# Down products over three PSUM banks, a top-two in three parts, and row halves in turn for lone key scores

**Profiler page.** The page is one execution under the profiler, slowest core; times in us unless marked ns, Lnnn a source line. Parts: engine busy times, 40 slices in busy tenths (PEclk is TensorE's granted clock), DMA queues, the critical chain, the costliest instruction groups (busy, mean ns, idle before and its releaser), DMA issues.

```text
span 151.2 us, 3157 instructions
## 1 busy us (share of the span) xinstructions
PE 123.3 (81%) x1108; PEld 75.6 (50%) x1108; DVE 119.8 (79%) x303; ACT 80.3 (53%) x176; POOL 44.0 (29%) x85
## 2 busy tenths in 40 slices
PE   0199798646155999999998997999999996899962
PEld 0065487232011443443443543456787895788851
DVE  6533977779797989899999377564789998999973
ACT  3021822751030778888987678695455652655610
POOL 8260001007220122022021214244444562554530
PEclk9999999999855589999999999999999999999999
DMA  4999304846421751000000000000000000010001
GB/s 130 330 362 341 94 4 66 173 83 100 87 58 23 153 87 27 11 0 9 4 0 7 4 4 0 0 4 0 4 0 0 0 4 0 0 35 2 0 4 35
DMA packets 8255, 8.49 MB, mean 56 GB/s; under 512 B 808, under 2 KB 6320, under 8 KB 8240
## 3 DMA queue, kind: packets, MB, share of 16 engines
q1 hardware_dynamic: 7952, 7.47, 20.7%
q10 hardware_dynamic: 288, 0.82, 1.7%
HBM read 4.75 MB, written 0.26 MB: 33 GB/s over the span
## 4 chain that ended last, share of the span: by engine, by line
PE 50%; DVE 31%; issue 5%; ACT 5%; POOL 4%; DMA 2%; DVEq 0%; POOLq 0%; ACTq 0%
PE ps L1014 10%; PE ps L971 7%; PE ps L987 6%; PE ps L1029 5%; DVE m L748 5%; PE ps L1048 4%; PE ps L1032 4%; DVE big L729 4%; DVE big L710 3%; DVE xbo L740 3%; DMA xs<-x 2%; PE ps L859 2%; DVE xn L533 2%; ACT big L482 2%; DVE big L713 1%
## 5 line engine op out<-in xcount | busy, mean ns | idle before, releaser
L748 DVE TENSOR_REDUCE m<-ps 128x2 f32<-128x1024 f32 x32 | 38.1, 1222 | 3.5 <-PE ps L971 3.0
L457 ACT ACTIVATE pT<-ps 128x512 f32<-128x512 f32 x64 | 34.8, 598 | 7.8 <-PE ps L987 7.5
L313 POOL TENSOR_TENSOR big<-big 128x256 f32<-128x256 f32 x32 | 25.0, 781 | 33.4 <-DVE big L713 33.4
L971 PE MATMUL ps<-kst,qst 64*128 64x512 bf16 x64 | 20.4, 438 | 6.3 <-DVE m L748 5.2
L1029 PE MATMUL ps<-xnT,wexp 128*128 128x256 f32 x64 | 20.3, 398 | 1.7 <-DVE big L710 1.7
L987 PE MATMUL ps<-qst,kst 64*128 64x256 bf16 x128 | 20.8, 285 | 0.9 <-ACT pT L457 0.8
L1014 PE MATMUL ps<-pT,vaug 128*32 128x256 f32 x256 | 20.9, 399 | 0.0
L482 ACT ACTIVATE big<-ps,bup 128x256 f32<-128x256 f32 x32 | 15.0, 468 | 10.7 <-PE ps L1032 10.4
L486 ACT ACTIVATE big<-big 128x256 f32<-128x256 f32 x32 | 13.2, 414 | 11.7 <-DVE big L710 11.0
L1032 PE MATMUL ps<-xnT,wexp 128*128 128x256 f32 x64 | 19.0, 379 | 0.0
L1048 PE MATMUL ps<-wexp,big 128*128 128x128 f32 x128 | 17.2, 279 | 1.3 <-DVE xbo L740 1.3
(11 more groups left out here) (128 smaller groups left out, 146.5 us busy)
## 6 DMA issues: line engine op xcount, KB each, us to landing
wexp<-gu SPq DMA_DIRECT2D x1, 2048.0 KB, 11.3
kst<-kparts SPq DMA_DIRECT2D x16, 128.0 KB, 3.2
qst<-qparts SPq DMA_DIRECT2D x16, 64.0 KB, 2.4
ctx_sb<-ctxT ACTq DMA_DIRECT2D x1, 512.0 KB, 4.7
w<-pack SPq DMA_DIRECT2D x1, 412.0 KB, 5.5
w<-pack ACTq DMA_DIRECT2D x1, 290.0 KB, 3.4
xs<-x SPq DMA_DIRECT2D x2, 128.0 KB, 4.3
out<-xbo SPq DMA_DIRECT2D x2, 128.0 KB, 1.8
```

Source lines behind the costliest of these rows:

```text
L313: nc.gpsimd.tensor_tensor(gu3[:, n % 2, :], g1[:, n % 2, :], u3[:, n % 2, :], ALU.mult).then_inc(gu3_ready, 1)
L457: nc.scalar.activation(pT2[:, g % RING, 1 - k:4:2, :], psb(4 + k).rearrange("p (j q) -> p j q", j=2), ACT.Exp, scale=float(HD2) ** -0.5).t ...
L748: nc.vector.tensor_reduce(m2[:, qt, 2 * pair:2 * pair + 2], ps[:, s2_bank(g):s2_bank(g) + 2, :], AX.X, ALU.max, negate=True).then_inc(m2_r ...
L971: last = mm(psb(s2_bank(g) + s), qst[half, pair, b, qt * P:(qt + 1) * P], kst[half, pair, b * SK:(b + 1) * SK], start=True, stop=True)
```

**Timings so far.**

| | before |
|---|---|
| median of three runs | 153.17 us (152.77 to 153.98) |
| the profiled execution's own time | 153.06 us |
| its span | 151.2 us |
| TensorE matmul busy | 123.3 us (81%) |
| VectorE busy | 119.8 us (79%) |
| ScalarE busy | 80.3 us (53%) |
| GpSimd busy | 44.0 us (29%) |

**Task.**

```python
scores = jnp.einsum('bhqd,bhkd->bhqk', qh, kh) / jnp.sqrt(jnp.float32(d))   # d = 8
p = jax.nn.softmax(scores, axis=-1)
attn = jnp.einsum('bhqk,bhkd->bhqd', p, vh)
...
logits = flat @ router_weight.T + router_bias
scores = jax.nn.softmax(logits, axis=-1)
topk_w, topk_idx = jax.lax.top_k(scores, TOP_K)
gu = jnp.einsum('th,ehn->ten', flat, gate_up_proj) + gate_up_bias
gate = jnp.minimum(gu[..., :I], LIMIT)
up = jnp.clip(gu[..., I:], -LIMIT, LIMIT)
act = (up + 1.0) * gate * jax.nn.sigmoid(gate * ALPHA)
down = jnp.einsum('tei,eih->teh', act, down_proj) + down_bias
gathered = jnp.take_along_axis(down, topk_idx[:, :, None], axis=1)
out = (gathered * topk_w[:, :, None]).sum(axis=1)
```

**Patch.** Down products take banks 4, 5 and 6 in turn, so that each waits for the combine three before it. A table (DOWN_AT) gives the chunk ahead of which each down product stands: up to product 8 as before, then products 9 to 13 ahead of chunks 26 to 30, one each; two are left behind the last chunk instead of four. Combines follow the same table. The top-two of a batch is cut into three functions, called in three successive steps or chunks, and the turned weights and the bias move by one step or chunk. Key scores without row scores beside them wait for both banks at once and then make their four products with the row half changing from one to the next.

```diff
--- before.py
+++ after.py
@@ -207,7 +207,7 @@
 
         X1_STEP = 0
 
-        BACKGROUND = {4: ("xn2", 1), 5: ("q2", 1), 28: ("o2T", 0), 29: ("y2", 0), 32: ("xn3", 0), 33: ("router", 0), 36: ("cwT", 0), 37: ("bias", 0)}
+        BACKGROUND = {4: ("xn2", 1), 5: ("q2", 1), 28: ("o2T", 0), 29: ("y2", 0), 32: ("xn3", 0), 33: ("router", 0), 37: ("cwT", 0), 38: ("bias", 0)}
         Y2_STEP, ROUTER_STEP = (g for g in sorted(BACKGROUND) if BACKGROUND[g][0] in ("y2", "router"))
 
         def uses_at(g):
@@ -223,7 +223,8 @@
         chunk_at = {**{FFN_FROM + n: n for n in range(NC * AHEAD)}, **{41: 8, 42: 9, 44: 10}}
         CHUNKS_IN_STEPS = len(chunk_at)
 
-        LATE = {11: ("o2T", 1), 12: ("y2", 1), 15: ("xn3", 1), 19: ("router", 1), 23: ("cwT", 1), 25: ("bias", 1)}
+        LATE = {11: ("o2T", 1), 12: ("y2", 1), 15: ("xn3", 1), 19: ("router", 1), 24: ("cwT", 1), 25: ("bias", 1)}
+        DOWN_AT = {**{NC * m: m - AHEAD for m in range(AHEAD, 13)}, 26: 9, 27: 10, 28: 11, 29: 12, 30: 13}
         Y2_CHUNK, ROUTER_CHUNK = (n for n in sorted(LATE) if LATE[n][0] in ("y2", "router"))
         USES = ([("xn2", 0), ("q2", 0)]
                 + [u for g in range(LAST + 1) for u in uses_at(g)] + [LATE[n] for n in sorted(LATE)])
@@ -233,6 +234,7 @@
         s2_bank = lambda g: 2 - 2 * (g % 2)
         XNT_BANK = (6, 7)
         M7 = 7
+        down_bank = lambda m: 4 + m % 3
         unit = lambda u: (u // QUADS, u % QUADS)
 
 
@@ -663,7 +665,7 @@
                     dve.wait_ge(m7_full, k + 1)
                     nc.vector.tensor_tensor(acc[:, tt, :], ps[:, M7, 0:S].rearrange("p (t d) -> p t d", t=2), x2[:, tt, :], ALU.add).then_inc(m7_read, 1)
 
-            def top_two(b):
+            def best_scores(b):
 
                 tt = slice(2 * b, 2 * b + 2)
                 dve.wait_ge(ex_ready, b + 1)
@@ -673,6 +675,10 @@
                 for t in tiles_of(b):
                     last = nc.vector.max(top[:, t, :], sc[:, t, :])
                 link(last)
+
+            def best_experts(b):
+
+                tt = slice(2 * b, 2 * b + 2)
                 for t in tiles_of(b):
                     last = nc.vector.max_index(topi[:, t, :], top[:, t, :], sc[:, t, :])
                 link(last)
@@ -681,6 +687,10 @@
                 for k in range(2):
                     last = nc.vector.tensor_tensor(hit[:, k, tt, :], iota, topf[:, tt, k:k + 1].to_broadcast([P, 2, NE]), ALU.is_equal)
                 link(last)
+
+            def expert_weights(b):
+
+                tt = slice(2 * b, 2 * b + 2)
                 for k in range(2):
                     last = nc.vector.tensor_tensor(hw[:, k, tt, :], hit[:, k, tt, :], top[:, tt, k:k + 1].to_broadcast([P, 2, NE]), ALU.mult)
                 link(last)
@@ -688,6 +698,8 @@
                 dve.wait_ge(cw_ready, b + 1)
 
                 link(nc.vector.tensor_scalar(cwh[:, tt, :], cw[:, tt, :], 0.5, None, ALU.mult))
+
+            TOP_TWO = (best_scores, best_experts, expert_weights)
 
             single("q2", 0)
             turn_p(3)
@@ -716,8 +728,8 @@
 
             def expert_chunk(n):
                 expert_half(n)
-                if n % NC == NC - 1 and n // NC >= AHEAD:
-                    combine(n // NC - AHEAD)
+                if n - 1 in DOWN_AT:
+                    combine(DOWN_AT[n - 1])
 
             def activate(n):
 
@@ -737,7 +749,7 @@
                 else:
                     dve.wait_ge(dn_used, 2 * (m - b))
                 for t in tiles_of(b):
-                    nc.vector.scalar_tensor_tensor(acc[:, t, :], ps[:, 4 + m % 2, (t % 2) * D:(t % 2 + 1) * D], cwh[:, t, e:e + 1], acc[:, t, :],
+                    nc.vector.scalar_tensor_tensor(acc[:, t, :], ps[:, down_bank(m), (t % 2) * D:(t % 2 + 1) * D], cwh[:, t, e:e + 1], acc[:, t, :],
                                                    ALU.mult, ALU.add).then_inc(acc_ready if e == NE - 1 else dn_used, 1)
 
             def row_maxima(g):
@@ -764,8 +776,8 @@
                         single(kind, k)
                 if g == Y2_STEP + 1:
                     normalise(2, x2, tiles_of(0), 5)
-                if g == ROUTER_STEP + 1:
-                    top_two(0)
+                if ROUTER_STEP < g <= ROUTER_STEP + 3:
+                    TOP_TWO[g - ROUTER_STEP - 1](0)
                 if g in chunk_at:
                     expert_chunk(chunk_at[g])
             for n in range(CHUNKS_IN_STEPS, NX * NC):
@@ -774,10 +786,10 @@
                 expert_chunk(n)
                 if n == Y2_CHUNK:
                     normalise(2, x2, tiles_of(1), 6)
-                if n == ROUTER_CHUNK:
-                    top_two(1)
+                if ROUTER_CHUNK <= n < ROUTER_CHUNK + 3:
+                    TOP_TWO[n - ROUTER_CHUNK](1)
             activate(NX * NC - 1)
-            for m in range(NX - AHEAD, NX):
+            for m in range(NX - 2, NX):
                 combine(m)
 
 
@@ -988,6 +1000,19 @@
                               start=True, stop=True)
                 last.then_inc(st_ps, 1)
 
+            def key_heads_alone(g):
+
+                b, quad = unit(g // 4)
+                k0 = b * SK + g % 4 * P
+                pe.wait_ge(p2_ready, 2 * g)
+                for j in range(2):
+                    for k in range(2):
+                        half = slice(STACK * (1 - k), STACK * (2 - k))
+                        last = mm(ps[:, 4 + k, j * S:(j + 1) * S], kst[half, 2 * quad + j, k0:k0 + P], qst[half, 2 * quad + j, b, :],
+                                  start=True, stop=True)
+                        if j:
+                            last.then_inc(st_ps, 1)
+
             def scores(g):
 
                 rows, keys = 2 <= g < STEPS, LAG2 <= g < STEPS + LAG2
@@ -995,10 +1020,12 @@
                     pe.wait_ge(d_nm[(g - LAG2) // 4], 16)
                 if rows:
                     row_waits(g)
+                if keys and not rows:
+                    key_heads_alone(g - LAG2)
                 for k in range(2):
                     if rows:
                         row_head(g, k)
-                    if keys:
+                    if rows and keys:
                         key_heads(g - LAG2, k)
 
             def weighted_values(g):
@@ -1037,22 +1064,24 @@
                 if m < 2:
                     pe.wait_ge(d_dn, 32)
                     pe.wait_ge(p2_ready, 2 * STEPS)
-                if m >= 2:
-
-                    if (m - 2) % NE == NE - 1:
-                        pe.wait_ge(acc_ready, 2 * ((m - 2) // NE + 1))
+                if m == 2:
+                    pe.wait_ge(oq_ready, UNITS)
+                if m >= 3:
+
+                    if (m - 3) % NE == NE - 1:
+                        pe.wait_ge(acc_ready, 2 * ((m - 3) // NE + 1))
                     else:
-                        pe.wait_ge(dn_used, 2 * (m - 1 - (m - 2) // NE))
+                        pe.wait_ge(dn_used, 2 * (m - 2 - (m - 3) // NE))
                 for j in range(2):
                     for c in range(NC):
-                        last = mm(ps[:, 4 + m % 2, j * D:(j + 1) * D], act_sb[:, m % AHEAD, c, j * P:(j + 1) * P], dn_sb[:, e, c, :],
+                        last = mm(ps[:, down_bank(m), j * D:(j + 1) * D], act_sb[:, m % AHEAD, c, j * P:(j + 1) * P], dn_sb[:, e, c, :],
                                   start=(c == 0), stop=(c == NC - 1))
                 last.then_inc(dn_ps, 1)
 
             def chunk(n):
 
-                if n % NC == 0 and n // NC >= AHEAD:
-                    down(n // NC - AHEAD)
+                if n in DOWN_AT:
+                    down(DOWN_AT[n])
                 up(n)
 
 
```

**Forecast.** From about 92 us TensorE was taken to bound the steps with key scores and expert chunks, then VectorE and TensorE in turns. Gains 0.5 + 0.7 + 0.6 + 0.8 = 2.6 us, partly overlapping, gave 150.8 us, range 149.5 to 152.2.

**After the run.** New time over old: 1.0062, so slower.

The changed kernel takes 154.15 us (median) against 153.32 us of the kernel before in the same series: a ratio of 1.0062, with a 95% interval of 1.0038 to 1.0087. It is slower by about 0.6%, where 150.8 us was forecast. The profiled execution took 153.93 us, its span is 152.0 us.

The account below looks back on a forecast made before the run.

Parts of the forecast that it names:

- The end: Tail after the last chunks: three banks and a catch-up take 3.3 us out of it, of which 0.8 us is kept.
- The second batch's top-two in three parts: Second top-two, stopping TensorE 1.68 us: VectorE's work is only moved, TensorE's backlog behind it shrinks; 0.6 us won.
- The first batch's top-two in three parts: First top-two, ScalarE standing 1.51 us, TensorE 0.85: the gate gets through after the first part; 0.7 us won.
- The lone key scores with the row half changing from one product to the next: Lone key score steps: two pairs save 0.11 us each, in some five steps bound by TensorE; 0.5 us won.
- The way to a slower kernel that the forecast named: Chunks 26 to 30: down and combine cost about 0.5 us each, ending near 154.8 us; slower by over 1%: 0.06.

**Why the prediction was wrong.**

The main cause is the catch-up of the down products: two of them, with their combines, were moved from behind the last chunk into chunks 26 to 30. With the down products alone put back to one for every two chunks and four at the end (three banks kept), the kernel takes 152.33 us instead of 154.15: the catch-up costs 1.8 us and makes the difference between a faster kernel (ratio to the kernel before 0.9932, 0.9900 to 0.9963) and a slower one (1.0062). Stretches below run from the start of one chunk's gate product on TensorE to another's, or to the start of the last combine; a chunk is one half of one expert for one batch.

- **The end, forecast to win 0.8 us: the sign was wrong.** The forecast counted 3.3 us out of the tail (the wait of 1.28 us for a bank and two down products) and kept 0.8 of it, since TensorE was almost full in the late chunks that take the two products over. That should have been a charge at full price. From chunk 26 to 31 TensorE was busy 6.43 of 6.44 us before. The two products moved there (0.89 us each from start to the next work, 1.78 us) made that stretch longer by 1.77 us: 8.21 us, 8.13 of them busy. Against the same kernel without the catch-up (6.11 us) it is 2.10 us more. The tail gave back 1.23 us only, and 0.80 of that comes without the catch-up. In the tail TensorE was not full: with two products left instead of four it waits 1.33 us for the activation of the last chunk, a wait that the four products had covered. What shortens the tail is mostly the bank, not the catch-up, which bought 0.43 us of it: with the old rhythm and three banks the stretch behind chunk 31 goes from 6.30 to 5.50 us, and chunks 26 to 31 do not grow.
- **The second batch's top-two in three parts, forecast to win 0.6 us: it loses.** With the old rhythm of down products, putting it back in one piece brings the kernel from 152.33 to 151.30 us. The forecast read TensorE's wait of 1.68 us as something to be won. But it came from VectorE, which the forecast itself had as nearly full, and the cut took no work from it: TensorE's one wait became 0.83, 0.41 and 0.95 us, 2.19 us in all. The stretch from chunk 21 to 26 takes 11.10 us with the parts and 10.04 us without, both with the third bank (10.28 us in the kernel before, 10.03 with the bank alone). Of the 1.06 us between them 0.57 is idle time of TensorE. The other 0.49 us is in its busy time for the same products (8.81 against 8.32 us): a product ahead of a wait counts its full 0.59 us, where otherwise the next begins after 0.43. The 0.95 us came with the bias product being left where it was while the turned weights moved one chunk towards it; moving the bias a chunk on, and one down product with it, takes that wait away and shortens the stretch to 10.61 us, but the time stays at 152.35 us. How the rest of the loss comes about is open.
- **The first batch's top-two in three parts, forecast to win 0.7 us: right.** The stretch from chunk 0 to 21 went from 39.24 to 38.46 us, 0.78 us. It is 38.45 to 38.47 us in every run that has the first top-two in parts, also with the old order of the key scores' row halves, and 39.24 us with the third bank alone, so neither of these makes it. The way was the one forecast: ScalarE's wait of 1.51 us became 0.47 and 0.41 us. A likely reason why the second differs, which no run tests, is the room on VectorE: in the steps behind the first top-two it has long gaps (busy 5.36 of 9 us between 95 and 104 us in the profile before), and TensorE and ScalarE carry the time.
- **The lone key scores with the row half changing from one product to the next, forecast to win 0.5 us: nothing.** The forecast divided the 0.33 us from the first of four key score products to the next work by 0.11 us and called it three products' time, with only the middle two at once, so that two pairs would take 0.22 us. That reading was wrong: in the kernel before, two of the four already begin within 0.01 us of each other and the other two 0.12 us later, and the next work begins 0.2 us after these. The changed kernel has the same. With the halves in turn it is still 0.33 us, and with both orders in otherwise equal kernels the stretches agree to 0.01 us (151.30 us with, 151.04 us without). The Trainium skill, "TensorE: Matmul & The Clock Gate", section "Part 3: Packing small matmuls — row/col tiling", states that products in different row groups run at once. The starts in pairs agree with it, if the two of a pair lie in different halves, which the rows do not name; and the old order had them as well. What fills the 0.2 us is not shown.
- **The way to a slower kernel that the forecast named** was the right one in kind: a down product and a combine in each of chunks 26 to 30, at 0.5 us per chunk, with little back from the tail and nothing won before, near 154.8 us. The five chunks cost 1.77 us, 0.35 us each, the tail returned 1.23 us, and ahead of them 0.78 us won met 0.82 us lost, so that the kernel ended 0.6% slower. The forecast gave 0.06 to slower by over 1% and 0.18 to within 1%, where it ended; the misjudgement was to take the products out of the tail at more than they cost in the full chunks.

The third bank by itself, on the kernel before, gave 152.83 us (ratio 0.9966, 0.9933 to 0.9999); it shortened the stretch behind chunk 31 by 0.41 us and also the two ahead of it, by 0.25 and 0.26 us, which the forecast did not count. With the first top-two in parts as well the kernel took 151.0 us (old order of the row halves) and 151.3 us (halves in turn). So the change held a gain of over 1%, and the catch-up and the second top-two in parts spent it.

**What to carry to other kernels.**

Before work is moved from a tail into the steady part, read the busy time of the engine in the stretch that receives it: where it is full, the stretch grows by the whole of the moved work, and the tail returns only what did not cover another wait. In this kernel, cutting a block into parts helped where the engine that runs it has gaps behind it; where that engine itself was full, the cut spread the wait and made it longer. And a time from the start of one group to the next is not a count of products: look at the starts inside the group before dividing it. When one side of a handover is moved by a step, look at the distance to the other side.

**What the runs showed of the hardware.**

A VectorE operation with two operands in SBUF took longer here when a GpSimd product had just begun. Of the 32 activations of the kernel before (VectorE, L729) 31 took 0.41 to 0.43 us and one 0.99 us:

```profile
137.63 0.72 POOL L313 TENSOR_TENSOR big<-big 128x256 f32<-128x256 f32 x1 [0.97 <-DVE big L713]
137.65 0.99 DVE L729 SCALAR_TENSOR_TENSOR big<-big 128x256 f32<-128x256 f32 x1
```

It began 0.02 us behind GpSimd's product and ended 0.29 us after it, while the others, but for the last chunk's, begin some 0.2 us ahead of that product. The kernel with the third bank alone has the same once, no other run has it:

```profile
138.15 1.00 DVE L730 SCALAR_TENSOR_TENSOR big<-big 128x256 f32<-128x256 f32 x1
```

The Trainium skill, "SBUF — State Buffer", section "SBUF: two separate sides", says that the two engines share a port pair, which the first to start holds for its whole instruction when VectorE reads two operands in SBUF and GpSimd reads SBUF too; these rows agree. The operation became 0.57 us longer, but little of that reached the kernel: from chunk 26 to 31 the kernel with the third bank alone took 6.18 us, and 6.11 us with the same bank and no such row (old rhythm of the down products).
